# A chunked delta rule: decay spans by a VectorE scan, query transposes moved ahead of the solve, block inverse in place over four turns

### What is the reference?

```python
def step(S, x):
    qt, kt, vt, bt, gt = x
    S = S * jnp.exp(gt)[..., None, None]
    kv = jnp.einsum('bhk,ebhkv->ebhv', kt, S)
    delta = (vt[None] - kv) * bt[..., None]
    S = S + kt[None, :, :, :, None] * delta[..., None, :]
    ot = jnp.einsum('bhk,ebhkv->ebhv', qt * scale, S)
    return (S, ot)
S0 = jnp.zeros((E, Bs, H, DK, DV), jnp.float32)
_, o = jax.lax.scan(step, S0, xs)
```

### What does the change do?

The decay matrix `dec` is no longer made from difference matmuls on TensorE, fed by columns that ScalarE spread; instead TensorE transposes the gates, a DMA through DRAM spreads them to all partitions, and a scan over 1,024 elements on VectorE adds them up, placed behind the right-hand rows. The key stage is split over two turns (F and E). The query transposes and sums (`queries`) move from behind `merge_w128` to the place right behind `apply_state`, ahead of the key transposes, the first merge and the solve. The inverse of the 32x32 blocks is made in place in one of two buffers, with rows spread over four turns in place of two. The scaling of the keys (`kd`) and the fading of the state (`s1`) move from VectorE to GpSimd. The gather of the late keys and values keeps its place and its waits on indices and on `r`, and gets one more, on `kd`.

```diff
@@ -1419,7 +1420,7 @@
 def delta_rule(nc, k, a, d, keep):
 
 
-    E, G, M, L = 9, 10, 1, 2
+    E, F, G, M, L = 9, 10, 11, 1, 2
...
+                def store_decays(w):
+                    if w.begun(F - 2):
+                        sp.wait_ge(*VD.after(w.at(F - 2), "span"))
+                        held(sp, passed_sp)
+                    sp.wait_ge(*SF.after(w.at(F), "gT"))
+                    held(sp, passed_sp)
+                    sp.dma_start(d["decays"][w.buf(F, 2)], gT[:, w.buf(F, 2)]).then_inc(grow_out, 16)
+
+                def spread_decays(w):
+                    sp.wait_ge(*VD.after(w.at(F - 1), "span"))
+                    held(sp, passed_sp)
+                    sp.wait_ge(grow_out, w.at(F).of(16, 16))
+                    held(sp, passed_sp)
+                    sp.dma_start(flat(gg), d["decays"][w.buf(F, 2)].rearrange("h i -> (h i)").partition_broadcast(P)).then_inc(gg_in, 16)
+
...
                     pool.wait_ge(*idx_l_in.after(w.at(L, 2), b))
                     pool.wait_ge(*VC.after(w.at(L - 2), "r"))
...
+                def key_scales(w):
+                    p, b = w.at(L), w.buf(L, 2)
+                    pool.wait_ge(*GS.after(w.at(L - 1), "exk"))
+                    held(pool, passed_pool)
+                    nc.gpsimd.tensor_copy(on[:], keep["goes_on"][:, bass.ds(w.at(L + 1).of(1, 0), 1)]).then_inc(*GS.done("on"))
+                    pool.wait_ge(*GS.after(p, "on"))
+                    pool.wait_ge(*SE.after(p, "dec1"))
+                    held(pool, passed_pool)
+                    nc.gpsimd.tensor_scalar(exk[:, b].rearrange("p (q n) -> p n q", n=2), dec[:, w.buf(L, NB), :, P - 1].rearrange("p (n q) -> p n q", n=2), on[:], None, ALU.mult).then_inc(*GS.done("exk"))
...
+                def scaled_keys(w):
+                    p, b = w.at(M), w.buf(M, 2)
+                    pool.wait_ge(*GS.after(p, "exk"))
+                    pool.wait_ge(*xl_in.after(w.at(M, 2), b))
+                    pool.wait_ge(*TC.after(w.at(M - 2), "s"))
+                    held(pool, passed_pool)
+                    nc.gpsimd.tensor_tensor(heads(kd[:, b]), heads(xk[:, b, 0:DIM]), over_c(exk[:, b]), ALU.mult).then_inc(*GL.done("kd"))
+
+                def faded_state(w):
+                    pool.wait_ge(*VC.after(w.at(), "s"))
+                    pool.wait_ge(*VL.after(w.at(1), "gselB"))
+                    held(pool, passed_pool)
+                    nc.gpsimd.tensor_tensor(s1[:], state[:], over_c(gsel[:, w.buf(1, 2)]), ALU.mult).then_inc(*GC.done("s1"))
+
                 def turn(w):
+                    if w.begun(M):
+                        scaled_keys(w)
                     if w.begun(G):
                         gather_early(w)
                     if w.begun(L):
                         gather_late(w)
-
+                        key_scales(w)
+                    if w.begun(M):
+                        faded_state(w)
+
+                give_credit(pool, GS, GL, GC)
...
+                def lanes(w, ahead, rows):
+                    g, odd = group(w, ahead), (w.t + ahead) // 4 % 2
+                    y = lane[:, odd]
+                    if rows[0] == ROWS[0]:
+                        dve.wait_ge(lanes_in, g.of(16, 16))
+                        nc.vector.memset(y.rearrange("p j i -> p (j i)")[:, 0:TR * TR:TR + 1], -1.0).then_inc(*VX.done("diag"))
                     for j in rows:
                         n = TR - 1 - j
-                        part = lane_p[:, 0:n * j].rearrange("p (i c) -> p i c", c=j)
+                        part = lane_p[:, 0:n * j].rearrange("p (c i) -> p c i", i=n)
                         dve.wait_ge(*VX.after(g, "diag" if j == ROWS[0] else f"x{j - 1}"))
-                        nc.vector.tensor_tensor(part, lane_a[:, j, j + 1:TR].unsqueeze(2).to_broadcast([P, n, j]),
-                                                lane_x[:, j, 0:j].unsqueeze(1).to_broadcast([P, n, j]), ALU.mult).then_inc(*VX.done(f"p{j}"))
+                        nc.vector.tensor_tensor(part, y[:, j, j + 1:TR].unsqueeze(1).to_broadcast([P, j, n]),
+                                                y[:, 0:j, j].unsqueeze(2).to_broadcast([P, j, n]), ALU.mult).then_inc(*VX.done(f"p{j}"))
                         dve.wait_ge(*VX.after(g, f"p{j}"))
-                        below = lane_x[:, j + 1:TR, 0:j]
-                        nc.vector.tensor_tensor(below, below, part, ALU.subtract).then_inc(*VX.done(f"x{j}"))
+                        beyond = y[:, 0:j, j + 1:TR]
+                        nc.vector.tensor_tensor(beyond, beyond, part, ALU.subtract).then_inc(*VX.done(f"x{j}"))
 
...
-                    nc.vector.tensor_tensor(s1[:], state[:], over_c(gsel[:, b]), ALU.mult).then_inc(*VC.done("s1"))
 
...
-                    dve.wait_ge(*VC.after(c, "s1"))
+                    dve.wait_ge(*GC.after(c, "s1"))
...
+                def spans(w):
+                    dve.wait_ge(gg_in, w.at(E).of(16, 16))
+                    dve.wait_ge(*SE.after(w.at(E - 1), "dec1"))
+                    nc.vector.tensor_tensor_scan(flat(span), flat(gg), flat(restart), -30000.0, ALU.add, ALU.max).then_inc(*VD.done("span"))
 
...
                     begun, phase = w.begun(), w.t % 4
-                    share = {0: (range(1, 5), range(5, 9), range(9, 13), 4), 1: (range(13, 18), range(18, 23), range(23, TR - 1), 3)}.get(phase)
-                    if share and not w.begun(share[3]):
-                        share = None
+                    ahead = {3: 5, 0: 4, 1: 3, 2: 2}[phase]
+                    share = {3: ((), range(1, 5), range(5, 11)),
+                             0: (range(11, 14), range(14, 17), range(17, 19)),
+                             1: (range(19, 22), range(22, 25), range(25, 27)),
+                             2: (range(27, TR - 1), (), ())}[phase] if w.begun(ahead) else ((),) * 3
                     if begun:
                         rows(w)
-                    if share:
-                        lanes(w, share[3], share[0])
+                    if w.begun(E):
+                        spans(w)
+                    if share[0]:
+                        lanes(w, ahead, share[0])
                     if begun:
                         advance(w)
-                    if share:
-                        lanes(w, share[3], share[1])
+                    if share[1]:
+                        lanes(w, ahead, share[1])
                     if begun:
                         outputs(w)
-                    if share:
-                        lanes(w, share[3], share[2])
+                    if share[2]:
+                        lanes(w, ahead, share[2])
                     if w.begun(L):
                         scales(w)
-                    if phase == 3 and w.begun(5):
-                        lanes(w, 5, (), True)
                     if w.begun(E):
                         key_grams(w)
...
-                def key_rows(w):
-                    act.wait_ge(*TE.after(w.at(E), "k"))
-                    act.wait_ge(*TC.after(w.at(E - NK), "kq"))
-                    nc.scalar.copy(flat(kT[:, w.buf(E, NK)]), e_[1][:]).then_inc(*SE.done("kT"))
+                def turned_rows(w):
+                    act.wait_ge(*TF.after(w.at(F), "k"))
+                    if w.begun(F - 2):
+                        act.wait_ge(grow_out, w.at(F).of(16, -16))
+                    nc.scalar.copy(gT[:, w.buf(F, 2), 1:P], e_[0][0:H, 1:P]).then_inc(*SF.done("gT"))
+                    act.wait_ge(*TC.after(w.at(F - NK), "kq"))
+                    nc.scalar.copy(flat(kT[:, w.buf(F, NK)]), e_[1][:]).then_inc(*SF.done("kT"))
+                    nc.scalar.copy(lb[:, w.buf(F, 2)], xe[:, w.buf(F, 2), KEY_LB:KEY_G]).then_inc(*SF.done("lb"))
 
...
                 def decays(w, n):
                     p, b = w.at(E), w.buf(E, 2)
-                    act.wait_ge(*TE.after(p, f"diff{n}"))
+                    act.wait_ge(*VD.after(p, "span"))
+                    act.wait_ge(*SF.after(p, "lb"))
                     act.wait_ge(*VL.after(w.at(E - NB), f"pm{n}"))
+                    act.wait_ge(*GS.after(w.at(E - NB), "exk"))
                     for q in range(4):
-                        col = KEY_LB + 2 * q + n
-                        last = nc.scalar.activation(dec[:, w.buf(E, NB), 4 * n + q], quads(e_[n][:])[:, q], ACT.Exp, bias=xe[:, b, col:col + 1])
...
                 def keys(w):
-                    p, b = w.at(E), w.buf(E, 2)
-                    pe.wait_ge(*xe_in.after(w.at(E, 2), b))
+                    b = w.buf(F, 2)
+                    pe.wait_ge(*xe_in.after(w.at(F, 2), b))
+                    pe.wait_ge(*SF.after(w.at(F - 1), "kT"))
                     pe.wait_ge(*VE.after(w.at(E - 1), "b1"))
+                    nc.tensor.transpose(e_[0][0:H, 0:P], xe[:, b, KEY_G:KEY_W], ident).then_inc(*TF.done("g"))
                     for q in range(4):
                         last = nc.tensor.transpose(e_[1][:, q * P:(q + 1) * P], xe[:, b, q * P:(q + 1) * P], ident)
-                    last.then_inc(*TE.done("k"))
-
...
```

(150 more changed lines are left out.)

27 lines of the change are left out of this document (7 added, 20 removed).

### What did one profiled run look like?

How to read it: one execution, slowest core, us unless ns; L and a number is a source line. 1 busy time by engine, 2 the same in 40 slices (tenths; PEclk the granted TensorE clock), 3 DMA queues, 4 the chain that set the end, 5 groups by cost and what they waited for, 6 DMA issues and landing times. The chain is left out here.

```text
span 7132.2 us, 144828 instructions
## 1 busy us (share of the span) xinstructions
PE 5388.7 (76%) x46453; PEld 3569.8 (50%) x46453; DVE 3811.4 (53%) x7795; ACT 2459.5 (34%) x5711; POOL 2338.9 (33%) x2230
## 2 busy tenths in 40 slices
PE   6798800055999999700799999999999999896666
PEld 5344300012444444300677777777777787774222
DVE  4455503544555555520565565665666656655666
ACT  1111100011333333300555555555555555552111
POOL 4100075622444444355111111111111111115887
PEclk6899955598999999955888888989999889987888
DMA  1233354576444444310444344444444444444555
GB/s 30 90 94 92 91 128 111 152 208 184 127 135 129 132 133 127 100 7 6 107 113 110 105 106 112 117 117 114 115 116 115 117 112 114 117 112 136 165 165 155
DMA packets 950731, 822.59 MB, mean 115 GB/s; under 512 B 675494, under 2 KB 676267, under 8 KB 950010
## 3 DMA queue, kind: packets, MB, share of 16 engines
q1 hardware_dynamic: 804791, 532.80, 27.4%
q0 software_dynamic: 133024, 261.57, 13.3%
q10 hardware_dynamic: 12320, 20.49, 0.8%
HBM read 477.21 MB, written 336.53 MB: 114 GB/s over the span
## 5 line engine op out<-in xcount | busy, mean ns | idle before, releaser
L1255 PE MATMUL tokens_p_w<-tokens_w,tokens_xT 128*125 128x512 f32 x2560 | 1133.9, 596 | 0.0
L1621 POOL DMA_INDIRECT delta_xv<-values,delta_idx_l x162 | 158.9, 981 | 2006.5 <-DVE delta_s L1668 2005.9
L1255 PEld LDWEIGHTS tokens_p_w<-tokens_w,tokens_xT 128*125 128x125 f32 x2560 | 468.9, 188 | 543.4 <-issue 543.1
L1745 ACT ACTIVATE delta_gb<-all_at_or_after,delta_xe 128x128 f32<-128x128 f32 x1360 | 415.9, 392 | 323.5 <-DMA delta_xe<-keys,delta_idx_e 323.5
L1844 PE MATMUL delta_e<-all_ident,delta_xe 128*128 128x128 f32 x676 | 130.9, 325 | 505.4 <-DMA delta_xe<-keys,delta_idx_e 308.1
L1759 ACT ACTIVATE delta_dec<-delta_e,delta_xe 128x128 f32<-128x128 f32 x1352 | 386.2, 368 | 271.4 <-PE delta_e L1852 271.4
L1656 DVE TENSOR_TENSOR delta_lane_x<-delta_lane_x,delta_lane_p 128x30 f32<-128x30 f32 (+2 forms) x1230 | 408.5, 332 | 42.9
L1851 PE MATMUL delta_e<-delta_gb,all_before 128*128 128x512 f32 x676 | 424.3, 714 | 0.2 <-ACT delta_gb L1745 0.2
L1652 DVE TENSOR_TENSOR delta_lane_p<-delta_lane_a,delta_lane_x 128x30 f32<-128x30 f32 (+2 forms) x1230 | 405.4, 330 | 34.8
L1698 DVE TENSOR_TENSOR delta_bm<-delta_e,delta_dec 128x512 f32<-128x512 f32 x338 | 216.3, 681 | 379.5 <-PE delta_e L1857 369.1
L2128 PE MATMUL out_p_y<-out_w,out_xT 128*125 128x512 f32 x640 | 370.1, 731 | 59.4 <-ACT out_xT L2141 59.4
(11 more groups left out here) (348 smaller groups left out, 11699.2 us busy)
## 6 DMA issues: line engine op xcount, KB each, us to landing
o<-delta_o SPq DMA_DIRECT2D x160, 256.0 KB, 2.3
values<-tokens_row SPq DMA_DIRECT2D x80, 448.0 KB
within<-delta_bm SPq DMA_DIRECT2D x672, 32.0 KB, 1.6
delta_lane_a<-within SPq DMA_DIRECT2D x42, 512.0 KB
inv<-delta_lane_x SPq DMA_DIRECT2D x41, 512.0 KB, 2.6
invT<-delta_lane_t SPq DMA_DIRECT2D x41, 512.0 KB, 3.5
delta_U<-invT SPq DMA_DIRECT2D x648, 32.0 KB, 3.2
agg<-edges_blank SPq DMA_DIRECT2D x1, 18711.0 KB
```

Source lines behind the costliest of these rows:

```text
L1255: last = nc.tensor.matmul(p_w[j][b][0:TP, :], xT[:, b, c], w[:, j, c], start=c == 0, stop=c == KC - 1)
L1745: last = nc.scalar.activation(gb[:, 4 * n + q], k["at_or_after"][:], ACT.Copy, scale=xe[:, b, col:col + 1])
```

### What were the times without the change?

| | before |
|---|---|
| time, median of 3 runs | 7131.23 us (7116.03 to 7133.48) |
| profiled execution | 7133.9 us, its span 7132.2 us |
| mean granted clock of TensorE | 0.858 |
| busy over the span: PE, DVE, ACT, POOL | 76%, 53%, 34%, 33% |
| window 4500 to 5500 us, all delta rule: PE, DVE, ACT, POOL busy | 914.1, 630.9, 561.5, 156.9 us |
| granted clock in that window | 0.92 |

### Faster or slower?

Change in run time: +32.5%.

| | before | after |
|---|---|---|
| time, median | 7132.35 us (7116.03 to 7134.12, 4 runs) | 9446.26 us (9443.62 to 9449.49, 4 runs) |
| ratio | | 1.3251, 95% interval 1.3228 to 1.3274 |
| mean granted clock of TensorE | 0.858 | 0.670 |
| one turn of the delta rule, from the late keys' gathers | 18.86 us | (8768.0 - 3439.0) / 161 = 33.10 us |

The change costs 2,314 us. The delta rule's turns account for nearly all of it: 14.24 us a turn, times 161, is 2,293 us.

What follows compares the result with a forecast made beforehand. The prediction took the delta rule's serial turns as the bound: 9.2 us to the solve, 14.2, 0.4 and 0.6 make 24.4 us a turn, 5.5 more, about +890 us over 161 turns; 8,020 us, range 7,720 to 8,330.

Steps and rivals of the forecast that it cites:

- the chain through the late gather: Delta rule turn: rows release the gather, query transposes wait for its data, so the solve starts 9.2 us after the rows.
- the rise that was forecast, 890 us: Whole delta rule: 5.5 us more a turn than before, over 161 turns about +890 us.
- a colder TensorE was to add 0.6 us a turn: TensorE in each delta rule turn: a colder engine adds 0.6 us.
- The sum: Delta rule turn, rows to next rows: 9.2 us to the solve, then 14.2, 0.4 and 0.6; 24.4 us.
- 14.2 us for the work: From solve to next rows: 15.2 us before, less second difference and queries, plus an exposed ScalarE copy; estimated 14.2.
- 0.4 for the inverse behind the outputs: Delta rule turn, after the outputs: block inverse work placed there adds 0.4 us.
- the idle stretch that it forecast itself: TensorE between the rows and the query transposes: 6.4 us of waiting for the late gather.
- the gather lands 6.2 us behind the rows: Late keys' gather: issued 2.1 us after the rows, 3.5 us to landing, at least 5.6, say 6.2 with values ahead.
- the forecast 24.4: One delta rule turn after the change: 24.4 us, 5.5 more than before.
- the rest of the change, taken alone, shortens a turn: Delta rule turn: difference matmuls off TensorE (2.5 us), decay columns off ScalarE, scaling and fading on GpSimd, inverse spread; no total given.
- Other side: Gather lands while TensorE would wait anyway; a turn takes some 16.5 us, the kernel 6,745 us; chance of faster 0.06.

### Why was the prediction wrong?

The prediction gave 8,020 us with a range of 7,720 to 8,330; the kernel took 9,446 us. The direction was right, and so was the chain through the late gather. But the rise that was forecast, 890 us, is less than half of the 2,314 measured, and above all the price of the clock was wrong.

**Main cause.** The change places the query transposes ahead of the solve in TensorE's order. They read a gather into the buffer that this turn's right-hand rows have just read, so the gather can only start after the rows, and rows, gather, transposes and solve became one chain. TensorE waits 1,542 us for it in the changed kernel, 25 us before, and the work behind each wait runs at the lower clock. With that one move made in the kernel before, and nothing else, it took 9,334.9 us and waited 1,540 us: 2,201 us of loss from the move alone. With the move undone in the changed kernel, it took 7,673.5 us; with four buffers, so that the gather need not wait for the rows, 7,524.5 us.

**Step that failed: a colder TensorE was to add 0.6 us a turn.** No row stood behind the 0.6. In one turn of the changed kernel, from 5513 to 5545 us, TensorE idles 9.66 us; its clock, at 1.00 when the wait begins, is at 0.50 when it ends and stays there for 19.6 us of nearly unbroken work, until the next products with the state. The solve's 16 matmuls take 3.67 us in place of 2.00. From the solve to the end of the next rows the sum had 14.2 us for the work, 0.4 for the inverse behind the outputs and 0.6 for the clock, 15.2 in all; measured were 20.8. When ten matmuls on constants filled the wait, the gather landed nearly as late (7.5 us behind the rows), but the granted clock from 4000 to 6000 us was 0.91, not 0.55, and the kernel took 8,342.9 us. So 1,103 of the 2,314 us lost are the clock: 6.9 us a turn, where the sum had 0.6. The sum charged the work on the critical path by rows taken at a clock of 0.87 to 1.00, though the idle stretch that it forecast itself was several us long. The Trainium skill's page "TensorE: Matmul & The Clock Gate", section "HAM oscillation — how this bites in real kernels", describes this: a wait for a DMA between groups of matmuls can throw the clock back to half in every turn of a loop. The trace agrees: the granted clock was 0.63 over the wait of that turn and 0.50 over the 19.6 us behind it.

**Term that was mis-sized: the gather lands 6.2 us behind the rows.** It landed 7.7 us behind them in that turn. The values' gather took 2.06 us to issue, where it took 0.98 us before (mean of 162): the scan of 2.28 us that the change places right behind the rows runs on VectorE at that moment. Where no scan ran beside it, the issue was short: 0.94 us (median) with four buffers, when it comes ahead of the rows, and 0.98 us (mean) with the one move made in the kernel before, when it comes behind them; there the data landed 6.6 us behind the rows (mean of 31 turns), against 7.6 us in the changed kernel (30 turns). The longer issue is 1.1 of the 1.5 us. The solve so started 11.5 us behind the rows, not 9.2; part of the difference is again the clock, since transposes, key transposes and the first merge ran at 0.50.

**What the sum was set against.** It was built from one turn before, which lasts 16.1 us, and then compared with the mean turn of 18.9. These two gathers of the late keys, one turn apart, stand in the trace of the kernel before:

```profile
5037.26 0.95 POOL L1622 DMA_INDIRECT delta_xk<-keys,delta_idx_l  x1 [0.30 <-issue]
...
5053.41 0.95 POOL L1622 DMA_INDIRECT delta_xk<-keys,delta_idx_l  x1 [0.30 <-issue]
```

From 4500 to 5500 us turns took 16.1 to 21.5 us, so it was one of the shortest. The sum gave no reason why the 2.7 us by which a mean turn is longer should vanish; set against its own turn it gives 8.3 us more a turn, some 8,460 us in all. In the changed kernel the mean turn is 33.1 us, 8.7 above the forecast 24.4: 2.3 of these stand ahead of the solve and 5.6 behind it in the turn read, and 0.8 is what the mean turn has over that one.

**That the rest of the change, taken alone, shortens a turn: not shown, and not so in any run.** With the transposes put back the kernel took 7,673.5 us, 7.45% more than before, and with four buffers 7,524.5 us. The clock was 0.90 from 4000 to 6000 us before, 0.65 and 0.69 in these two. That the difference matmuls, which the change removes, had held it up is likely but not shown: no run puts them back alone. Three matmuls on constants added to the four buffers brought the clock to 0.86 and the time to 7,277.6 us, so the clock gives back at least the 247 us between those two. What the rest of the change would be worth at a clock that stays up, with no added work, stays open, and so does what the scan, the spread gates and GpSimd's new work cost by themselves.

**Other side.** The way to a faster kernel, 6,745 us, needed the gather to land while TensorE would have waited anyway. It never did: TensorE waited for it in all 162 transposes.

### What carries over to other kernels?

Before work is moved ahead in an in-order engine, follow its input back to what releases it: a step whose data start moving only after this turn's own result turns a hidden transfer into a link of the serial chain. When a forecast has TensorE idle for several us in each turn, price what stands behind the idle time at the lower clock as well as at the upper, and give both sums. Build the sum from a turn of mean length, or set it against the turn it was built from. And look at the granted clock before a saving of TensorE work is booked: here two kernels with less of it and short waits (284 and 185 us in all) ran at 0.65 and 0.69, where the kernel before had 0.90.

### What did the runs show of the hardware that was not expected?

- Busy work did not bring the clock back at once: after the wait TensorE was busy 18.84 of 19.6 us (four stretches from 5521.4 to 5541.0 us, summed) at a granted clock of 0.50, and only then rose to 0.93.
- A scan on VectorE over 128x1024 float32 (2.28 us) goes with a longer issue of an indirect DMA on GpSimd: the issue took 2.06 us when it met the scan, 0.94 to 0.98 us when it did not. Why is not shown.
- Ten matmuls of no use in each turn made a kernel 1,103 us faster: the granted clock from 4000 to 6000 us went from 0.55 to 0.91.
